# Segment maximum of two graph attention layers as one pipeline, with its chunk carries joined at the nodes

## The chip, the cores and the metric

The kernel runs on one core of a Trainium2 chip, in one launch. The metric is the device time of that launch in microseconds; lower is better. The core's engines are TensorE (PE; its weight loads are listed as PEld), VectorE (DVE), ScalarE (ACT), GpSimd (POOL) and SyncE (SP), which issues most DMA transfers. Indirect transfers, in which each partition names its own row of a DRAM table, are issued by GpSimd.

## The reference

Four graph layers with residuals run over 6,250 nodes with 256 features and 100,000 edges. Layers 0 and 1 are attention layers with 8 and 4 heads; only they are touched by the change. Of layer 0, cut to what matters:

```python
a_src = jnp.einsum('nhd,hd->nh', xh, att_src)      # one scalar per node and head
a_dst = jnp.einsum('nhd,hd->nh', xh, att_dst)
e = jax.nn.leaky_relu(a_src[src] + a_dst[dst], NEG_SLOPE)
m = jax.ops.segment_max(e, dst, num_segments=N)    # maximum over the edges of each node
e = jnp.exp(e - m[dst])
denom = jax.ops.segment_sum(e, dst, num_segments=N)
msg = xh[src] * (e / denom[dst])[:, :, None]
out = jax.ops.segment_sum(msg, dst, num_segments=N)
```

Layer 0 adds a self loop per node. Layer 1 does the same with 4 heads, the roles of `src` and `dst` exchanged, and without self loops. The segment maximum needs only `max(a_src[src])` per node, since the leaky ReLU rises throughout and `a_dst` is the same for all edges of a node.

## The kernel before

Edges are sorted by node into `ST` = 832 tiles of 128 slots. `gathered` holds one scalar per slot and head, `order.key` the node of a slot; both are laid out with the slot in a tile on the partitions (128) and the tile along the row (832). `NT` = 49 node tiles of 128 nodes hold the node side.

**Lookup (layer 1).** `look_up_scalars` fills `gathered`. It works in groups of 8 tiles, 104 in all. The first `pool_groups` groups are fetched by GpSimd, eight indirect gathers a group, from a small DRAM table. The others are made on the core: VectorE compares the low seven bits of each node number with 0 to 127 (`hot_lo`, 1,024 elements) and the high bits with 0 to 48 (`hot_hi`, 392 elements), PE turns `hot_lo`, ScalarE copies it (`hot_t`), PE multiplies it with the node scalars of all 49 tiles (`look`), and VectorE multiplies with `hot_hi` in four instructions (`masked`) and sums over the tiles. Both sides run at the same time, and the stage ends when both have ended. `hot_hi` and `hot_lo` have the eight tiles of the group innermost, and the product writes `masked` with the head outside the node tile while it reads with the head inside, so its writes jump.

**Segment maximum.** `segment_max` cuts the row of tiles into `C` chunks (16 in layer 0, 32 in layer 1), so that after a transpose the 128 partitions are chunk x head, and each partition runs along its slots in order: 6,656 columns in layer 0, 3,328 in layer 1. Its blocks run one after the other; a block ends on all engines before the next begins.

- Block 1: for each of the `TB` batches (52 or 26), VectorE stages 128 keys and 128 values (L1520), PE turns them (L1531), ScalarE copies both (L1540).
- Block 2: VectorE makes the row number of each node's last slot (L1586 to L1593), marks where the key changes (L1596, L1597), and scans along the row (L1601): running maximum, restarted at each new key. A node's slots may cross from one chunk to the next. So the first and last key and the last maximum of each chunk go to DRAM and come back with the chunks along the row (L1571, L1573); VectorE scans over the chunks, the carries go to DRAM and back (L1575, L1577), and the whole scan runs again with them as its start (L1615). Then each batch is copied, turned back and copied again (L1620, L1635, L1644), and SyncE stores all running maxima (L1579).
- Block 3: GpSimd gathers, for each node tile, the row of each node's last slot (L1652), 49 gathers.

**Node side.** `count_columns` turns the edge counts. `attention_nodes` replaces the maximum of nodes without edges, takes the leaky ReLU, and in layer 0 sets the accumulator to the self loop's message, for which it loads all rows (L1695) and multiplies them by their weights (L1726); in layer 1 it clears the accumulator (L1714). Then `gather_sum_attention` begins with its first index load (L1751). Each of these functions is a scope of its own: at its end its semaphores are cleared and all engines meet.

`Chain.step` counts each instruction up and waits for it before the next. `loop` unrolls the first rounds and runs the rest in a hardware loop.

Of the kernel before, what the change touches and what calls it, by code (L numbers as in the profile page):

```python
# [15 lines left out]
P = 128  # L16
# [7 lines left out]
U = 8  # L24
# [127 lines left out]
def column(hot, j, u):  # L152
    return hot[:, j, u // 2, :, u % 2]
# [1094 lines left out]
def look_up_scalars(nc, c, name, gather_idx, heads, small_dram, gathered, pool_groups):  # L1248
# [11 lines left out]
    with ExitStack() as ctx:  # L1260
# [7 lines left out]
        iotas = s.sb("iotas", [P, P, U], F16)  # L1268
        hot_hi = s.sb("hot_hi", [P, 2, NT, U], F16)
        hot_lo = s.sb("hot_lo", [P, 2, P, U], F16)  # L1270
# [10 lines left out]
        s_turn_passed = s.sem("turn_passed")  # L1281
        with nc.Block() as block:
# [38 lines left out]
            def _(pe):  # L1321
                def turn_hot(g, j):
                    pe.wait_ge(s_hot, 2 * g + 2)
                    wait(pe, s_hot_t, g - 1)
                    hold(pe, s_turn_passed)
                    for u in range(U):
                        mm = pe.transpose(turned_hot[:, j % 2, u, :], hot_lo[:, j % 2, :, u], c.ident16[:, :])
                    mm.then_inc(s_turn, 1)

                def lookup(g, j):  # L1330
                    pe.wait_ge(s_hot_t, g + 1)
                    for b in range(U // B):
                        wait(pe, s_mask, g * (U // B) + b - 1)
                        for i in range(B):
                            to = look[:, b % 2 * 2 + i // IN_BANK, i % IN_BANK * NT * H:(i % IN_BANK + 1) * NT * H]
                            mm = pe.matmul(to.rearrange("p (t h) -> p t h", h=H), hot_t[:, j % 2, b * B + i, :],
                                           c.att[:, :, 0:H], start=True, stop=True)
                        mm.then_inc(s_look, 1)

                def look_body(g, j):  # L1340
                    if started(g, 1):
                        lookup(g - 1, (j - 1) % 4)
                    turn_hot(g, j)
                groups4(pe, LG, look_body)
# [3 lines left out]
            def _(dve):  # L1348
# [7 lines left out]
                ch.step(dve.tensor_copy(iotas[:, :, :], c.iota[:, :].unsqueeze(2).to_broadcast([P, P, U])))  # L1356

                def one_hots(g, j):
                    wait(dve, s_turn, g - 1)
                    for digits, hot, n in ((hi, hot_hi, NT), (lo, hot_lo, P)):  # L1360
                        dve.tensor_tensor(hot[:, j % 2, :, :], iotas[:, 0:n, :],
                                          digits[:, bass.ds((g + FIRST) * U, U)].unsqueeze(1).to_broadcast([P, n, U]),
                                          ALU.is_equal).then_inc(s_hot, 1)
# [128 lines left out]
def segment_max(nc, c, name, order, heads, gathered, carry_dram, carry2_dram, rows_dram):  # L1492
# [4 lines left out]
    L = TB * P  # L1497
    with ExitStack() as ctx:
        s = Scope(nc, ctx, name)
        s_max = s.sem("max")  # L1500

        key_t = s.sb("key_t", [P, TB, P])
        val_t = s.sb("val_t", [P, TB, P])
        new_t = s.sb("new_t", [P, TB, P])
        stage = s.sb("stage", [P, 2, 2, C, heads])
        ps = s.psum("ps", [P, 8, 512])
        s_st, s_tr, s_cp = s.sem("st"), s.sem("tr"), s.sem("cp")
        by_chunk = [order.key[:, :].rearrange("p (c b) -> p b c", c=C).unsqueeze(3).to_broadcast([P, TB, C, heads]),
                    gathered[:, :, 0:heads].rearrange("p (c b) h -> p b c h", c=C)]

        def batches(eng, body):
            loop(eng, TB // 2, lambda i: [body(i * 2 + k, k) for k in range(2)])

        with nc.Block() as block:
            @block.vector
            def _(dve):
                def body(b, k):
                    wait(dve, s_tr, (b - 1) * 2)
                    for i in range(2):
                        dve.tensor_copy(stage[:, k, i, :, :], by_chunk[i][:, bass.ds(b, 1), :, :].squeeze(1)) \  # L1520
                            .then_inc(s_st, 1)
                batches(dve, body)

            @block.tensor
            def _(pe):
                def body(b, k):
                    pe.wait_ge(s_st, b * 2 + 2)
                    wait(pe, s_cp, (b - 1) * 2)
                    pe.wait_ge(c.ready, 5)
                    for i in range(2):  # L1530
                        pe.transpose(ps[:, 2 * k + i, 0:P], stage[:, k, i, :, :].rearrange("p c h -> p (c h)"), c.ident[:, :]) \  # L1531
                            .then_inc(s_tr, 1)
                batches(pe, body)

            @block.scalar
            def _(act):
                def body(b, k):
                    act.wait_ge(s_tr, b * 2 + 2)
                    for i, to in enumerate((key_t, val_t)):
                        act.copy(to[:, bass.ds(b, 1), :].rearrange("p a e -> p (a e)"), ps[:, 2 * k + i, 0:P]).then_inc(s_cp, 1)  # L1540
                batches(act, body)
                act.wait_ge(s_cp, 2 * TB)

        key_l = key_t[:, :, :].rearrange("p b e -> p (b e)")
        val_l = val_t[:, :, :].rearrange("p b e -> p (b e)")
# [845 lines left out]
```

## Time and profile before

| | us |
|---|---|
| median of three runs (8829.20 to 8839.24) | 8835.01 |
| the profiled execution's own time | 8837.92 |
| its span in the trace | 8836.2 |
| PE busy | 6005.6 (68%) |
| GpSimd busy | 5142.5 (58%) |
| VectorE busy | 4502.2 (51%) |
| ScalarE busy | 2099.7 (24%) |

No engine is busy throughout, since the stages have different limits. Times in the trace are counted from the span's start. A timeline row gives the start, the duration, the engine, the line and operation, what is written and read, and in brackets how long the engine was idle before it and what ended that. "PEq" and "issue" there mean that nothing but the instruction stream itself was waited for. The duration of GpSimd's DMA rows is that of their issue, not of the transfer.

### The profile page before, as it was taken

How to read it: one execution, taken by the hardware profiler on the slowest of the kernel's cores; microseconds unless marked ns; L12 is line 12 of the kernel's file. 1: busy time of each engine (PE TensorE's matmuls, PEld its weight loads, DVE VectorE, ACT ScalarE, POOL GpSimd, SP SyncE). 2: the span in 40 equal slices, each digit the busy share in tenths (PEclk: the TensorE clock that was granted, in tenths of full speed). 3: DMA queues.
4: the chain of work that ended last, by engine and by line, in shares of the span. 5: the costliest groups of instructions: out<-in, count | busy, mean ns of one | idle time of the engine just before them, and what ended most of it. 6: DMA issues, size and time to landing. Idle time of an engine off the chain costs nothing. (4 is left out here: it accounts for less than half of the span.)

```text
span 8836.2 us, 148418 instructions
## 1 busy us (share of the span) xinstructions
PE 6005.6 (68%) x31121; PEld 4375.4 (50%) x31121; DVE 4502.2 (51%) x11183; ACT 2099.7 (24%) x5318; POOL 5142.5 (58%) x5386
## 2 busy tenths in 40 slices
PE   6566666888338888557368888599965555555554
PEld 5455555777225666346246666244434444444443
DVE  7544444444436666569456666422235555455555
ACT  1112322222125555221145554112100000200000
POOL 2777757777157777227467777000037777277774
PEclk6767767555568888779678888799987777777776
DMA  2000010000134444210034444333333333333334
GB/s 71 2 3 15 15 17 8 8 8 8 25 92 106 107 106 107 41 33 4 10 81 105 105 105 102 90 154 154 145 122 103 104 103 104 72 104 103 104 103 99
DMA packets 606664, 651.17 MB, mean 74 GB/s; under 512 B 443176, under 2 KB 490868, under 8 KB 599540
## 3 DMA queue, kind: packets, MB, share of 16 engines
q0 software_dynamic: 224832, 444.22, 19.9%
q1 hardware_dynamic: 381748, 206.01, 7.9%
q8 instruction: 31, 0.51, 0.0%
q14 instruction: 53, 0.43, 0.0%
HBM read 465.72 MB, written 172.97 MB: 72 GB/s over the span
## 5 line engine op out<-in xcount | busy, mean ns | idle before, releaser
L1764 POOL DMA_INDIRECT sum_rows<-rows,sum_idx x3328 | 3161.8, 950 | 2265.4 <-DMA sum_idx<-c_by_dst_src_rel 986.7
L1829 PE MATMUL sum_ps<-sum_rows,sum_sel 128*128 128x256 f32 x3328 | 1216.2, 545 | 967.7 <-DMA sum_rows<-rows,sum_idx 967.7
L1829 PEld LDWEIGHTS sum_ps<-sum_rows,sum_sel 128*128 128x128 f32 x3328 | 932.6, 287 | 1251.7 <-issue 957.4
L1937 PE MATMUL sum_ps<-sum_rows,sum_sel 128*128 128x264 f32 (+1 forms) x3328 | 1248.9, 507 | 314.8 <-DVE layer_acc L1982 290.2
L1805 DVE TENSOR_TENSOR c_acc<-c_acc,sum_ps 128x256 f32 x1664 | 701.3, 421 | 1030.0 <-PE sum_ps L1829 891.1
L1937 PEld LDWEIGHTS sum_ps<-sum_rows,sum_sel 128*128 128x128 f32 x3328 | 683.5, 237 | 728.7 <-DVE layer_acc L1982 364.1
L388 POOL DMA_INDIRECT slots_by_dst<-place_stage,place_idx x832 | 813.2, 977 | 292.2 <-issue 252.1
L388 POOL DMA_INDIRECT slots_by_src<-place_stage,place_idx x784 | 763.6, 974 | 376.0 <-issue 234.5
L1974 DVE TENSOR_TENSOR sum_rows<-sum_rows 128x256 f32<-128x256 f32 x1664 | 702.2, 422 | 549.4 <-DMA sum_rows<-rows,sum_idx 548.4
L2225 PE MATMUL proj_ps<-proj_w,proj_h_t 128*128 128x512 f32 x1960 | 850.7, 594 | 0.1
L1982 DVE TENSOR_TENSOR layer_acc<-layer_acc,sum_ps 128x264 f32 (+1 forms) x1664 | 709.6, 426 | 255.5 <-issue 142.7
L2225 PEld LDWEIGHTS proj_ps<-proj_w,proj_h_t 128*128 128x128 f32 x1960 | 370.2, 191 | 446.2 <-issue 445.7
L269 DVE TENSOR_TENSOR place_rest<-place_ps,place_near 98x64 f16<-98x64 f32 x200 | 44.9, 225 | 1047.9 <-ACT place_near L372 1047.9
L1307 POOL DMA_INDIRECT look_ring<-small,look_idx x320 | 303.2, 947 | 382.9 <-DMA look_idx<-c_by_src_dst 285.7
L2171 DVE COPY proj_stage<-proj_ps 128x512 f32<-128x512 f32 x245 | 169.6, 692 | 668.5 <-PE proj_ps L2225 668.5
L1929 PEld LDWEIGHTS sum_ps<-sum_own,sum_sel_t 128*128 128x128 f32 x3328 | 394.8, 195 | 97.3 <-issue 94.1
L1929 PE MATMUL sum_ps<-sum_own,sum_sel_t 128*128 128x16 f32 (+1 forms) x3328 | 407.7, 261 | 23.5 <-ACT sum_sel_t L1893 9.2
L325 PE MATMUL place_ps<-place_hot_lo,place_hot_hi 128*98 128x512 f16 (+3 forms) x1616 | 402.3, 421 | 0.0
L325 PEld LDWEIGHTS place_ps<-place_hot_lo,place_hot_hi 128*98 128x98 f16 x1616 | 299.6, 191 | 150.9 <-issue 108.1
L321 PE MATMUL place_ps<-place_rest,c_ident 98*98 98x512 f16 x202 | 125.5, 621 | 351.0 <-DVE place_rest L269 351.0
L2171 ACT COPY proj_stage<-proj_ps 128x512 f32<-128x512 f32 x245 | 143.4, 585 | 701.2 <-PE proj_ps L2225 701.2
L1797 DVE TENSOR_SCALAR sum_sel<-c_iota,c_by_dst_row,c_by_dst_norm 128x128 f32<-128x128 f32 x832 | 301.5, 363 | 6.8 <-issue 5.8
(343 smaller groups left out, 9319.3 us busy)
## 6 DMA issues: line engine op xcount, KB each, us to landing
rows<-proj_stage SPq DMA_DIRECT2D x49, 2560.0 KB
sum_rows<-rows,sum_idx POOLq DMA_INDIRECT x3328
place_own<-layer_att SPq DMA_DIRECT2D x832, 4.0 KB
slots_by_dst<-place_stage,place_idx POOLq DMA_INDIRECT x832
slots_by_src<-place_stage,place_idx POOLq DMA_INDIRECT x784
sum_own<-layer_pair SPq DMA_DIRECT2D x416, 8.0 KB
sum_own<-layer_pair SPq DMA_DIRECT2D x416, 4.0 KB
rows<-place_rows SPq DMA_DIRECT2D x49, 128.0 KB
```

The lines of the kernel that those rows point to most:

```text
L325: mm = pe.matmul(self.prefix[:, u:U, :], column(self.hot_hi, j, u), column(self.hot_lo, j, u).unsqueeze(1).to_broadcast([P, U - u, LO]), s ...
L388: pool.indirect_dma_start(self.slots_dram, bass.IndirectOffsetOnAxis(ap=self.idx[:, j, u:u + 1], axis=0), self.stage[:, j, u, :], None).th ...
L1307: pool.indirect_dma_start(ring[:, j, u, :], None, small_dram, bass.IndirectOffsetOnAxis(ap=idx[:, j, u:u + 1], axis=0)) \
L1764: pool.indirect_dma_start(rows[:, j % 2, u, 0:D], None, table_dram, bass.IndirectOffsetOnAxis(ap=idx[:, j, u:u + 1], axis=0)).then_inc(s_g ...
L1805: dve.tensor_tensor(acc, acc, ps[:, u % BANKS, 0:D], ALU.add).then_inc(s_acc, 1)
L1829: pe.matmul(ps[:, u % BANKS, 0:D], sel[:, j % 2, u, :], rows[:, j % 2, u, :], start=True, stop=True).then_inc(s_agg, 1)
L1929: mm = pe.matmul(look[:, u, :], sel_t[:, u, :], own[:, j, u, :], start=True, stop=True)
L1937: pe.matmul(ps[:, BANK0 + u % BANKS, 0:W], sel[:, j, u, :], rows[:, j % 2, u, 0:W], start=True, stop=True).then_inc(s_agg, 1)
L1974: dve.tensor_tensor(r, r, rows[:, j % 2, u, D:W].unsqueeze(2).to_broadcast([P, H, D // H]), ALU.mult).then_inc(s_msg, 1)
L1982: dve.tensor_tensor(acc, acc, ps[:, BANK0 + u % BANKS, 0:W], ALU.add).then_inc(s_acc, 1)
L2171: copy(stage[:, k, m * 512:(m + 1) * 512], ps[:, 2 + m % RING, :]).then_inc(sem, 1)
L2225: mm = pe.matmul(ps[:, 2 + m % RING, :], h_t[:, k, half, :], w[:, half, m * 512:(m + 1) * 512], start=half == 0, stop=half == 1)
```

## The change

**Segment maximum.** The passes become one loop of steps, each of two batches (256 columns): ScalarE stages the keys and GpSimd the values, PE turns both, ScalarE copies them out of PSUM, VectorE compares, scales and scans 256 columns from the last column of the step before, PE turns the result back, and ScalarE copies it into `out`. There are 26 steps in layer 0 and 13 in layer 1. The row numbers and the edge counts are made ahead of the loop and turned by PE first; `count_columns` is no longer called for layers 0 and 1.

**Carries.** The second scan, the store and the reload of the carries are gone. The maxima go to DRAM as they are, without what a node had in earlier chunks. What a chunk's first node carries in is made into a candidate per chunk and head (`cand`), stored with the number of that node, and loaded by `attention_nodes` to all partitions. There VectorE compares every node with every chunk's first node, adds the candidates, reduces over the chunks, and takes the maximum with the gathered row.

**Node side.** The 49 gathers move into `attention_nodes`, into the same block as the accumulator's load, the candidates' work and layer 1's clearing of the accumulator, which now comes first on VectorE.

**Lookup of layer 1.** `hot_hi` has the node tile innermost, `hot_lo` pairs of tiles; the node scalars are copied once to head x node tile, so that `look`, `hot_hi` and `masked` all run along the node tile. `hot_lo` is made ahead of `hot_hi`, and PE waits for it alone. GpSimd gets 36 groups in place of 40, the rest 68 in place of 64.

The core of the diff:

```diff
@@ look_up_scalars
-        hot_hi = s.sb("hot_hi", [P, 2, NT, U], F16)
-        hot_lo = s.sb("hot_lo", [P, 2, P, U], F16)
+        table = s.sb("table", [P, H, NT])
+        hot_hi = s.sb("hot_hi", [P, 2, U, NT], F16)
+        hot_lo = s.sb("hot_lo", [P, 2, U // 2, P, 2], F16)
...
-                                    masked[:, t:t + IN_BANK, :, :].rearrange("p u h t -> p u t h"),
+                                    masked[:, t:t + IN_BANK, :, :],
                                     look[:, b % 2 * 2 + i, 0:IN_BANK * NT * H]
-                                    .rearrange("p (u t h) -> p u t h", u=IN_BANK, h=H),
-                                    hot_hi[:, j % 2, :, t:t + IN_BANK].rearrange("p t u -> p u t").unsqueeze(3)
-                                    .to_broadcast([P, IN_BANK, NT, H]), ALU.mult)
+                                    .rearrange("p (u h t) -> p u h t", u=IN_BANK, h=H),
+                                    hot_hi[:, j % 2, t:t + IN_BANK, :].unsqueeze(2)
+                                    .to_broadcast([P, IN_BANK, H, NT]), ALU.mult)
@@ segment_max: GpSimd, ScalarE and VectorE of one step i, buffer k
+                    wait(pool, s_in, i - 1)
+                    pool.tensor_copy(val_s[:, k, :, :, :], val_by_b[:, bass.ds(i * 2, 2), :, :]).then_inc(s_val, 1)
...
+                    wait(act, s_in, i - 1)
+                    act.copy(key_s[:, k, :, :, :], key_by_b[:, bass.ds(i * 2, 2), :, :]).then_inc(s_key, 1)
...
+                    act.wait_ge(s_in, i + 1)
+                    act.copy(key_t[:, bass.ds(i * W, W)], ps[:, k, 0:W]).then_inc(s_kept, 1)
+                    wait(act, s_run, i - 1)
+                    act.copy(val_t[:, k, :], ps[:, 2 + k, 0:W]).then_inc(s_kept, 1)
...
+                    dve.wait_ge(s_kept, 2 * i + 2)
+                    wait(dve, s_run, i)
+                    dve.tensor_tensor(new_t[:, a:W], key_t[:, bass.ds(i * W + a, W - a)],
+                                      key_t[:, bass.ds(i * W + a - 1, W - a)], ALU.not_equal).then_inc(s_new, 1)
+                    dve.wait_ge(s_new, 2 * i + 1)
+                    dve.tensor_scalar(new_t[:, a:W], new_t[:, a:W], -BIG, None, ALU.mult).then_inc(s_new, 1)
+                    dve.wait_ge(s_new, 2 * i + 2)
+                    wait(dve, s_back, i - 1)
+                    dve.tensor_tensor_scan(run_t[:, k, :], new_t[:, :], val_t[:, k, :],
+                                           low[:, 0:1] if first else run_t[:, 1 - k, W - 1:W],
+                                           ALU.add, ALU.max).then_inc(s_run, 1)
@@ attention_nodes: GpSimd and VectorE
+                pool.iota(node[:, :], pattern=[[P, NT]], base=0, channel_multiplier=1).then_inc(s_node, 1)
+                for t in range(NT):
+                    pool.indirect_dma_start(c.seg_max[:, t, 0:H], None, rows_dram,
+                                            bass.IndirectOffsetOnAxis(ap=row_idx[:, t:t + 1], axis=0)).then_inc(s_max, 16)
...
+                for i, t in enumerate(range(0, NT, 7)):
+                    dve.tensor_tensor(some[:, :, :, :], gap[:, t:t + 7, :].unsqueeze(2).to_broadcast([P, 7, H, C]),
+                                      cand[:, :, :].unsqueeze(1).to_broadcast([P, 7, H, C]), ALU.add).then_inc(s_some, 1)
+                    dve.wait_ge(s_some, 2 * i + 1)
+                    dve.tensor_reduce(before[:, t:t + 7, :], some[:, :, :, :], AX.X, ALU.max).then_inc(s_some, 1)
+                    dve.wait_ge(s_some, 2 * i + 2)
+                dve.wait_ge(s_max, 16 * NT)
+                ch.step(dve.tensor_tensor(before[:, :, :], before[:, :, :], c.seg_max[:, :, 0:H], ALU.max))
```

What this moves in the program. First VectorE, in the second half of layer 0's segment maximum; a scan is listed here as SCALAR_TENSOR_TENSOR, and `max_` names are tiles of `segment_max`. Before:

```order
L1596 TENSOR_TENSOR max_new_t<-max_key_t 128x6655
L1597 TENSOR_SCALAR max_new_t<-max_new_t 128x6655
L1598 MEMSET max_new_t 128x1
L1599 COPY max_ends<-max_key_t 128x1
L1600 COPY max_ends<-max_key_t 128x1
L1601 SCALAR_TENSOR_TENSOR max_key_t<-max_new_t,max_val_t 128x6656
L1602 COPY max_ends<-max_key_t 128x1
```

One pass over all columns each. After, on the same engine, the loop's body with two steps and what follows it:

```order
L1655 TENSOR_TENSOR max_new_t<-max_key_t 128x256
L1657 REGISTER_ALU
L1658 TENSOR_SCALAR max_new_t<-max_new_t 128x256
L1661 SCALAR_TENSOR_TENSOR max_run_t<-max_new_t,max_run_t,max_val_t 128x256
L63 REGISTER_ALU
L63 COMPARE_AND_BRANCH
L1666 COPY max_ends<-max_run_t 128x1
L1667 COPY max_ends<-max_key_t 128x1
L1668 COPY max_ends<-max_key_t 128x1
L1670 TENSOR_TENSOR max_cont<-max_ch_in 8x15
```

The three passes have become a compare, a scale and a scan of 256 columns per step, and no second scan follows the work on the chunk ends.

Next GpSimd, from the end of the edge sort to layer 0's aggregation (`rows` are its feature rows). Before:

```order
L791 IOTA back_dst_iota_t 49x832
L1016 UNCONDITIONAL_BRANCH
L78 ISA
L1649 UNCONDITIONAL_BRANCH
L1652 DMA layer_seg_max<-maxima,max_row_idx 128x8 x49
L1648 UNCONDITIONAL_BRANCH
L78 ISA x3
L1868 UNCONDITIONAL_BRANCH
L1764 DMA sum_rows<-rows,sum_idx 128x256 x32
```

After, on GpSimd again (`val_s` are the staged values, the first six copies are unrolled):

```order
L1601 COPY max_val_s<-layer_gathered 128x256
L63 REGISTER_ALU
L63 COMPARE_AND_BRANCH
L1550 UNCONDITIONAL_BRANCH
L78 ISA
L1734 UNCONDITIONAL_BRANCH
L1736 IOTA nodes_node 128x49
L1738 DMA layer_seg_max<-maxima,layer_row_idx 128x8 x49
L1725 UNCONDITIONAL_BRANCH
L78 ISA
L1926 UNCONDITIONAL_BRANCH
```

GpSimd, idle through the segment maximum before, now stages one value copy a step, and its gathers have moved past a scope's end (L78) into the block of the node work.

Last VectorE in layer 1's lookup, one group ahead of the hardware loop. Before:

```order
L1361 TENSOR_TENSOR look_hot_hi<-look_iotas,look_hi 128x392
L1361 TENSOR_TENSOR look_hot_lo<-look_iotas,look_lo 128x1024
L1375 TENSOR_TENSOR look_masked<-look_ps,look_hot_hi 128x2x49x4 x4
L1383 TENSOR_REDUCE layer_gathered<-look_masked 128x32
L1361 TENSOR_TENSOR look_hot_hi<-look_iotas,look_hi 128x392
L1361 TENSOR_TENSOR look_hot_lo<-look_iotas,look_lo 128x1024
```

After, on VectorE again:

```order
L1366 TENSOR_TENSOR look_hot_lo<-look_iota_lo,look_lo 128x1024
L1370 TENSOR_TENSOR look_hot_hi<-look_iota_hi,look_hi 128x392
L1383 TENSOR_TENSOR look_masked<-look_ps,look_hot_hi 128x392 x4
L1391 TENSOR_REDUCE layer_gathered<-look_masked 128x32
L1366 TENSOR_TENSOR look_hot_lo<-look_iota_lo,look_lo 128x1024
L1370 TENSOR_TENSOR look_hot_hi<-look_iota_hi,look_hi 128x392
```

The number of instructions a group is the same; the two one-hots have changed places, and the four multiplies write 392 elements in one run each, where they wrote 2 x 49 x 4.

## Rows read from the trace of the kernel before

**Rows 1.** the stretches: times, busy us (instructions) of PE, PEld, DVE, ACT, POOL, PEclk, DMA, GB/s

```profile
2315.78:2446.71 130.93, 46.14 (x157) 27.16 (x157) 73.18 (x182) 35.09 (x156) 0.00 (x0) 0.50 0.06 26
2446.71:2552.12 105.41, 0.31 (x1) 0.18 (x1) 19.69 (x20) 1.81 (x2) 46.27 (x49) 0.50 0.24 63
3902.00:4266.50 364.50, 258.12 (x1536) 236.57 (x1536) 349.74 (x448) 64.77 (x64) 275.82 (x292) 0.91 0.09 4
4266.50:4305.80 39.30, 0.00 (x0) 0.00 (x0) 0.00 (x0) 0.00 (x0) 26.52 (x29) 0.50 0.09 3
4305.81:4381.54 75.73, 23.29 (x79) 13.60 (x79) 38.90 (x104) 17.54 (x78) 0.00 (x0) 0.50 0.06 23
4381.54:4467.16 85.62, 0.31 (x1) 0.18 (x1) 12.98 (x9) 0.00 (x0) 46.25 (x49) 0.50 0.06 1
```

**Rows 2.** timeline, layer 0's segment maximum: start, duration, engine, line, operation, idle before

```profile
2353.57 0.28 DVE L1586 TENSOR_TENSOR max_last_slot<-c_by_dst_start,c_by_dst_count 49x128 f32<-49x128 f32 x1 [1.93 <-PEq L1514]
...
2355.53 7.09 DVE L1596 TENSOR_TENSOR max_new_t<-max_key_t 128x6655 f32<-128x6655 f32 x1
...
2366.82 14.02 DVE L1601 TENSOR_TENSOR_SCAN max_key_t<-max_new_t,max_val_t 128x6656 f32<-128x6656 f32 x1
...
2381.06 0.35 SPq L1571 DMA_DIRECT2D ends<-max_ends  x1
2383.66 0.27 SPq L1573 DMA_DIRECT2D max_ch_in<-ends  x1
2386.54 0.17 DVE L1604 TENSOR_TENSOR max_cont<-max_ch_in 8x15 f32<-8x15 f32 x1 [5.51 <-DMA max_ch_in<-ends]
...
2436.29 0.34 SPq L1579 DMA_DIRECT2D maxima<-max_val_t  x1
2446.71 0.98 POOL L1652 DMA_INDIRECT layer_seg_max<-maxima,max_row_idx  x1 [172.63 <-PEq L1648]
```

**Rows 3.** timeline, from layer 0's last gather to the aggregation

```profile
2506.67 0.94 POOL L1652 DMA_INDIRECT layer_seg_max<-maxima,max_row_idx  x1 [0.30 <-issue]
...
2514.75 0.21 DVE L1676 COPY c_degree<-count_ps 128x49 f32<-128x49 f32 x1 [79.42 <-PE count_ps L1671]
...
2515.90 0.19 DVE L1702 TENSOR_SCALAR nodes_has<-c_degree 128x49 f32<-128x49 f32 x1 [0.93 <-PEq L79]
2516.12 0.57 DVE L1703 TENSOR_TENSOR nodes_m<-layer_seg_max,nodes_has 128x392 f32<-128x392 f32 x1
...
2521.55 0.53 ACT L1734 ACTIVATE nodes_weight<-nodes_z 128x392 f32<-128x392 f32 x1 [4.41 <-DVE nodes_z L1720]
2536.79 0.56 DVE L1723 COPY layer_acc<-nodes_weight 128x392 f32<-128x392 f32 x1 [15.27 <-DMA layer_acc<-rows]
2537.39 13.64 DVE L1726 TENSOR_TENSOR layer_acc<-layer_acc,nodes_weight 128x1792 f32<-128x1792 f32 x7
2552.12 0.51 SPq L1751 DMA_DIRECT2D sum_idx<-c_by_dst_src  x1
```

**Rows 4.** timeline, layer 1: its store, its first gather, its memset

```profile
4375.10 0.34 SPq L1579 DMA_DIRECT2D maxima<-max_val_t  x1
4381.54 0.94 POOL L1652 DMA_INDIRECT layer_seg_max<-maxima,max_row_idx  x1 [79.98 <-PEq L1648]
...
4455.59 10.68 DVE L1714 MEMSET layer_acc<- 128x12740 f32 x1 [2.72 <-issue]
```

**Rows 5.** timeline, layer 1's lookup: one-hot, four multiplies, GpSimd's last gather

```profile
4245.10 0.68 DVE L1361 TENSOR_TENSOR look_hot_lo<-look_iotas,look_lo 128x1024 f16<-128x1024 f16 x1
4245.70 2.85 DVE L1375 TENSOR_TENSOR look_masked<-look_ps,look_hot_hi 128x392 f32<-128x392 f32 x4
...
4300.61 0.94 POOL L1307 DMA_INDIRECT look_ring<-small,look_idx  x1 [0.30 <-issue]
```

**Rows 6.** groups by form, GpSimd and ScalarE: calls, busy us, mean ns, idle before

```profile
L112 POOL TENSOR_SCALAR_AFFINE_SELECT c_ident<-c_ident 128x128 f32<-128x128 f32 x1 | 0.3, 282 | 0.0
...
L1191 ACT COPY proj_rows<-proj_ps 128x256 f32<-128x256 f32 x49 | 18.3, 373 | 19.5 <-PE proj_ps L1217 18.4 <-DMA rows<-proj_rows 0.6
```

More of the change, by code:

```diff
@@ L1489, in _, with step_pairs, pair, segment_max @@
                 node_tiles(dve, keep)
-def segment_max(nc, c, name, order, heads, gathered, carry_dram, carry2_dram, rows_dram):
+def step_pairs(eng, count, body):
+    def pair(i):
+        body(2 * i, 0)
+        body(2 * i + 1, 1)
+    loop(eng, count // 2, pair, peel=3)
+    if count % 2:
+        body(count - 1, 0)
+def segment_max(nc, c, name, order, heads, gathered, ends_dram, cand_dram, rows_dram, row_idx):
     C = P // heads
     TB = ST // C
-    L = TB * P
+    STEPS = TB // 2
+    W = 2 * P
+    assert TB % 2 == 0
@@ L1511, in batches @@
[L1511 to L1542, printed above, removed]
@@ new lines, in segment_max @@
+        low = s.sb("low", [P, 1])
+        ps = s.psum("ps", [P, 8, 512])
+        key_by_b = order.key[:, :].rearrange("p (c b) -> p b c", c=C).unsqueeze(3).to_broadcast([P, TB, C, heads])
+        val_by_b = gathered[:, :, 0:heads].rearrange("p (c b) h -> p b c h", c=C)
+        s_in, s_kept, s_new, s_run, s_back, s_out, s_rows = (
+            s.sem(x) for x in ("in", "kept", "new", "run", "back", "out", "rows"))
+        s_key, s_val = s.sem("key"), s.sem("val")
+        s_slot, s_row, s_ends, s_chain, s_dma, s_cand, s_passed = (
+            s.sem(x) for x in ("slot", "row", "ends", "chain", "dma", "cand", "passed"))
@@ L1600, in _ @@
-                ch.step(dve.tensor_copy(ends[:, 1:2], key_l[:, L - 1:L]))
-                ch.step(dve.tensor_tensor_scan(key_l, new_l, val_l, -BIG, ALU.add, ALU.max))
-                dve.tensor_copy(ends[:, 2:3], key_l[:, L - 1:L]).then_inc(s_e, 1)
-                dve.wait_ge(s_d, 32)
+                                         in1=tile_f[:, :], op0=ALU.mult, op1=ALU.add).then_inc(s_slot, 1)
+                ch.step(dve.memset(low[:, :], -BIG))
+                ch.step(dve.memset(new_t[:, 0:1], 0.0))
@@ L1638, in _ @@
-            @block.scalar
-            def _(act):
-                act.wait_ge(s_f, 1)
-                def body(b, k):
-                    act.wait_ge(s_t2, b + 1)
-                    act.copy(back_e[:, bass.ds(b, 1), :, :].squeeze(1),
-                             ps[:, k, 0:P].rearrange("p (c h) -> p c h", c=C)).then_inc(s_c2, 1)
-                batches(act, body)
-        with nc.Block() as block:
-            @block.gpsimd
-            def _(pool):
-                for t in range(NT):
-                    pool.indirect_dma_start(c.seg_max[:, t, 0:heads], None, rows_dram,
-                                            bass.IndirectOffsetOnAxis(ap=row_idx[:, t:t + 1], axis=0)).then_inc(s_max, 16)
-                pool.wait_ge(s_max, 16 * NT)
+                ch.step(dve.tensor_scalar(cont[:, :], cont[:, :], 1.0, BIG, ALU.subtract, ALU.mult))
@@ L1657, in quarters @@
+                ch.step(dve.memset(cand[:, 0, 0:1], -BIG))
+                ch.step(dve.tensor_tensor(cand[:, 0, 1:C], run[:, 0:C - 1], cont[:, 1:C], ALU.add))
+                dve.tensor_copy(cand[:, 1, :], ch_in[:, :, 0]).then_inc(s_cand, 1)
+                dve.wait_ge(s_cand, 1)
 def quarters(g, j, each, more=0):
@@ L1689, in attention_nodes @@
         weight = s.sb("weight", [P, NT, H])
+        node = s.sb("node", [P, NT], I32)
+        cand = s.sb("cand", [P, H, C])
+        first = s.sb("first", [P, C])
+        gap = s.sb("gap", [P, NT, C])
+        some = s.sb("some", [P, 7, H, C])
+        before = s.sb("before", [P, NT, H])
         s_x, s_v, s_z, s_w, s_end = (s.sem(a) for a in ("x", "v", "z", "w", "end"))
+        s_node, s_cand, s_max, s_some, s_zero = (s.sem(a) for a in ("node", "cand", "max", "some", "zero"))
         with nc.Block() as block:
@@ L1713, in _ @@
                 if not loops:
[L1714 to L1715 removed]
+                    dve.wait_ge(s_zero, 1)
                     return
```

200 lines of the change are left out of this document (120 added, 80 removed).

## The prediction

> **What bounds the kernel now.** I read the stretches first [rows 1]. Four of them hold the segment maximum and the node work of the two attention layers: 130.9 and 105.4 us in layer 0, 75.7 and 85.6 us in layer 1. In none of them is an engine busy for more than 56% (73.2 of 130.9 us): the time is a chain of steps, not one engine's work. The third and fourth row are layer 1's lookup. There VectorE is busy 349.7 of 364.5 us, and then 39.3 us follow in which only GpSimd works, so GpSimd's 40 groups of gathers end the stage and VectorE's 64 groups end 39 us before it.
>
> The timeline of layer 0 [rows 2, 3] shows the chain step by step. Transposing takes from 2315.78 (the stretch's begin) to 2353.57. VectorE then makes the row numbers, two passes over 6,656 columns and a scan of 14.02 us. A round trip over DRAM follows (2381.06 to 2386.54), a second one with a second scan, the turn back, the store at 2436.29, and only at 2446.71 the first of 49 gathers. These end at 2507.6, VectorE starts at 2514.75, and then waits 15.27 us for the load of the accumulator, which was issued only then. Layer 1 is the same chain with half the columns, and ends in a memset of 10.68 us after the gathers, with 2.72 us of idle time ahead of it [rows 4].
>
> **The loop that replaces the passes.** A step is now two batches (256 columns). It asks VectorE for a compare, a scale and a scan, each waiting for the one before; PE for six transposes, ScalarE for four copies, GpSimd for one copy. There are 26 steps in layer 0 and 13 in layer 1. VectorE's price per column comes from the long forms [rows 2]: the compare 7.09 us / 6,655 = 1.07 ns, the scan 14.02 / 6,656 = 2.11 ns. To both I add 0.15 us that a short operation costs whatever its size (a 49-column one takes 0.19 us [rows 3], of which 0.05 are its columns). So the compare is 0.27 + 0.15 = 0.42, the scan 0.54 + 0.15 = 0.69. The scale lies between the 0.19 of 49 columns and the 0.42 of the compare; I take 0.30. Three gaps of 0.03 (2515.90 + 0.19 to 2516.12 [rows 3]) make 1.5 us. Loop counters and computed waits are in no row of this kind, and I add 0.1: **1.6 us a step**. Low end: a scale of 0.19 and no gaps, 1.3.
>
> The others must stay under it. ScalarE copies 256 columns out of PSUM in 0.37 us [rows 6]; I take its staging copy out of SBUF alike, so four are 1.5 in sum if none overlaps its neighbour, and they hang on each other only through PE. GpSimd's copy has no row. The nearest is its select on 128 columns at 0.28 us [rows 6]; doubled that is 0.56 for 256 columns, and as GpSimd's fixed part is in it twice, I take 0.4. It runs two steps ahead in its own buffers, so I let it cost nothing; the high end is that it stops VectorE, 1.6 + 0.56 = 2.2 us.
>
> Before the loop: the seven operations on node slots, 2353.57 to 2355.53 [rows 2], now come first and PE waits for them, 2.0 us. Then the first turn and its two copies, bounded by the old loop's pace, 37.8 us for 26 round trips = 1.45 us, and 2 x 0.37: together 4.2 us. Layer 0's last scan therefore ends at 2315.8 + 4.2 + 26 x 1.6 = 2361.6.
>
> **From the last scan to the first gather.** Three small copies, 0.5. The ends go to DRAM and the reload is issued 2.6 us later (2381.06 to 2383.66), 0.3 for that issue. Then SyncE issues the store of all maxima, which by then are turned back. From that issue to the first gather it was 10.4 us (2436.29 to 2446.71 [rows 2]); a further scope's end and an iota on GpSimd ahead of the gathers add 0.8. Sum 14.6: first gather at **2376.2**, 70.5 us earlier. The candidates' store is queued behind the maxima on SyncE; it is ready at 0.5 + 5.5 (2381.06 to 2386.54) + 2 for ten small operations = 8.0 after the scan, so in layer 0 the store hides it. In layer 1 the store needs 6.4 us (4375.10 to 4381.54 [rows 4]), so maxima would allow a gather after 10.6; the candidates after 8.0 + 2.6 + 0.8 = 11.4 are late by 0.8. Layer 1: 4.2 + 13 x 1.6 + 11.4 = 36.4 in place of 75.7 [rows 1], gain **39.3**.
>
> **Beside the gathers.** The 49 gathers stay as they are: 60.9 us (2446.71 to 2507.61). What is put beside them: nine broadcast loads and the accumulator's load on SyncE, on VectorE a compare and a scale over 784 (1,568) columns and seven pairs over 896 columns. At 1.07 ns a column and 0.15 each that is 17.5 us (20 and the memset's 10.7 in layer 1). All of it has 60 us of cover; without the cover it would be 17.5 and 31. After the gathers VectorE waits for their landing. It lies between 0 and 6.8 us behind the last (2507.61 to the PE work ahead of 2514.75); as a scope's end is 1.1 (2551.03 to 2552.12), I take 5.7. Then one more operation of 0.6, the old chain from 2515.90 to ScalarE's exponential at 2521.55 (5.65), that 0.6, the copy 0.6, the seven products 13.64 and the scope's end 1.1. From first gather to the aggregation: 60.9 + 5.7 + 0.6 + 5.65 + 0.6 + 0.6 + 13.64 + 1.1 = 88.8 against 105.4 [rows 1]: gain **16.6**, which is the 15.27 of idle time [rows 3] and the separate counting stage less the new operation. In layer 1 the memset and its idle time go (13.4), the counting stage (about 1.9), and 0.4 is added: gain **14.9**.
>
> **The lookup.** Four groups go from GpSimd to VectorE and PE. GpSimd's pace is 0.94 + 0.31 = 1.25 us a gather [rows 5], so 32 gathers are **40.0** us, if the other side is done in time: 68 groups in 288 x 1.25 = 360 us, 5.29 us a group, where 64 took 364.5, 5.70 a group. Four multiplies take 2.85 us now [rows 5], 0.71 each. An operation of the same 392 elements with contiguous writes takes 0.57 [rows 3], so 2.28 if they don't overlap; 392 x 1.07 ns = 0.42 each, 1.68, if only their columns count. The new one-hot of the node tile reads its digit with stride 0; for it I allow up to 0.57, in place of the 0.26 that 392 elements take at the pace of the 1,024-element one-hot (0.68 [rows 5]), so +0.15 to 0.3. That makes 5.70 - (0.57 to 1.17) + (0.15 to 0.3) = 4.7 to 5.4 us a group, 320 to 367 us. The middle is under 360, so I take the 40; the high end gives 33.
>
> **Sum.** 70.5 + 16.6 + 39.3 + 14.9 + 40.0 = 181.3. The profiled execution took 8837.9 us, 2.9 above the median of the three runs, so 8837.9 - 181.3 - 2.9 = **8654 us**.
>
> **Rivals.** (A) GpSimd's copy and VectorE's steps exclude each other: GpSimd has no copy out of SBUF beside VectorE in this trace, so nothing speaks against it. Each step is then longer by the copy, 0.4: 39 x 0.4 = 15.6, giving 8670 (0.56 a copy: 8676). The Trainium skill, "SBUF — State Buffer", Who interferes with whom, says that a Vector instruction with two SBUF inputs and a GpSimd instruction that reads SBUF hold one shared pair of ports in turn, each for its whole length. The compare and the scan both have two SBUF inputs, so by that rule this rival is the case; no run here shows it yet. (B) The multiplies don't get faster, as PSUM and not the order of writing sets their pace. VectorE then needs 68 x 5.70 = 388 us from 3902, ends at 4290, and the next stage starts 1 us later in place of 4305.8: gain 15 of the 40, giving 8679. For it speaks that PSUM is read either way; against it that 1.8 ns an element (0.71 / 392) is slower than the 1.07 of the long contiguous compare. (C) The loop is not VectorE's: copy, turn, copy, scan, turn back and copy wait for each other over two buffers only, and a step takes two old round trips, 2.9 us. 39 x 1.3 = 51, giving 8705. (D) The end on the other side: GpSimd's copy, with its 16 or 32 short runs a batch, is the loop's pace. The gains are eaten if a step takes 1.6 + 181 / 39 = 6.2 us; at 7 us the time is 8865. GpSimd's 0.28 for 128 columns speaks against twenty times that.
>
> **Chances.** Forecast (8640 to 8663) 0.52, A (8664 to 8676) 0.25, B (8677 to 8690) 0.10, C (up to 8730) 0.08, D 0.02; 0.03 for steps of 1.3 us or a store that is waited for less, 12 us and more below the forecast. The range that holds eight in ten is 8632 to 8700: below, the low step (39 x 0.3 = 12) and 10 for the landing and the scopes' ends; above, A and B and most of what lies between B and C. About 0.2% (18 us) is what a measurement of this kernel can tell from no change. Faster by more than that: 0.96; within it: 0.02; slower: 0.02.
>
> **What would show it.** The scans of 256 columns in the trace: ends 1.6 us apart (right), 2.0 with VectorE idle while GpSimd copies (A), or VectorE waiting for ScalarE or PE (C). First gathers 60 us and 36 us after the stretches begin. No idle time of VectorE behind the load of the accumulator. In the lookup the multiplies 0.45 to 0.57 us apart, GpSimd's last gather 40 us earlier and VectorE's last reduction ahead of it; if that reduction ends the stage, the 40 is wrong. The forecast is wrong as a whole if the gathers themselves slow down beside VectorE's work, from 1.25 us each: every 0.1 us costs 98 x 0.1 = 10 us.

## The result, and the profile after

The changed kernel takes 8710.67 us (median of four runs, 8707.04 to 8716.27) against 8835.48 for the kernel before beside it: 124.8 us less, a ratio of 0.986 with a 95% interval of 0.9848 to 0.9873. The forecast was 8654, with 8632 to 8700 as its range. The direction was right, the size was not: 56 of 181 us are missing.

The profiled execution took 8716.27 us, its span is 8714.5. The stretches that answer to [rows 1], in the same columns: layer 0 to its first gather and on to the aggregation, the lookup while VectorE works and after it, layer 1 to its first gather and on.

```profile
2338.95:2407.28 68.33, 42.37 (x158) 26.99 (x158) 43.94 (x102) 32.76 (x105) 12.33 (x28) 0.53 0.12 50
2407.28:2494.79 87.51, 0.00 (x0) 0.00 (x0) 36.83 (x36) 1.08 (x2) 49.41 (x49) 0.50 0.29 77
3850.00:4183.67 333.67, 238.16 (x1619) 209.17 (x1618) 321.75 (x472) 67.81 (x67) 255.66 (x257) 1.00 0.08 4
4183.67:4226.68 43.01, 0.00 (x0) 0.00 (x0) 0.00 (x0) 0.00 (x0) 26.06 (x28) 0.50 0.06 3
4226.68:4266.54 39.86, 21.63 (x80) 13.90 (x80) 24.49 (x63) 16.22 (x52) 5.70 (x14) 0.50 0.10 43
4266.54:4345.12 78.58, 0.00 (x0) 0.00 (x0) 30.99 (x25) 0.00 (x0) 58.61 (x49) 0.50 0.06 3
```

The first row also says what nobody had in the sum: layer 0's segment maximum begins at 2338.95, where it began at 2315.78. Ahead of it stands the edge sort, the same lines in both kernels. The balance:

| part | gain forecast | gain in the trace |
|---|---|---|
| edge sort, not touched | 0 | 2315.78 - 2338.95 = -23.2 |
| layer 0 to the first gather | 70.5 | 130.93 - 68.33 = 62.6 |
| layer 0, gathers to aggregation | 16.6 | 105.41 - 87.51 = 17.9 |
| lookup, from its first row to the next stage | 40.0 | 407.1 - 385.1 = 22.0 |
| layer 1 to the first gather | 39.3 | 75.73 - 39.86 = 35.9 |
| layer 1, gathers to aggregation | 14.9 | 85.62 - 78.58 = 7.0 |
| sum | 181.3 | 122.2 (the spans differ by 121.7) |

The path through layer 0 that answers to [rows 2, 3], timeline of the kernel after:

```profile
2343.51 0.42 DVE L1655 TENSOR_TENSOR max_new_t<-max_key_t 128x255 f32<-128x255 f32 x1 [1.33 <-ACT max_val_t L1614]
...
2390.71 0.75 DVE L1661 TENSOR_TENSOR_SCAN max_run_t<-max_new_t,max_run_t,max_val_t 128x256 f32<-128x256 f32 x1
...
2394.37 0.34 SPq L1558 DMA_DIRECT2D maxima<-max_out  x1
...
2407.28 1.01 POOL L1738 DMA_INDIRECT layer_seg_max<-maxima,layer_row_idx  x1 [0.55 <-issue]
...
2472.79 0.57 DVE L1760 TENSOR_TENSOR nodes_before<-nodes_before,layer_seg_max 128x392 f32<-128x392 f32 x1 [41.10 <-DMA layer_seg_max<-maxima,layer_row_idx]
...
2494.79 0.51 SPq L1809 DMA_DIRECT2D sum_idx<-c_by_dst_src  x1
```

The fill took 4.6 us (forecast 4.2), 26 steps 47.9 (41.6), the way to the first gather 15.8 (14.6), and the wait for the accumulator's load is gone.

### The profile page after: what moved, and what is told of

The parts are those of the page before. It is cut to its first block and busy times, and to the rows that moved or that the text cites. A ratio compares the mean times of both kernels' runs of the same rounds, so it can differ in the third digit from the quotient of the medians.

```text
span 8714.5 us, 147478 instructions
## 1 busy us (share of the span) xinstructions
PE 5897.7 (68%) x31217; PEld 4269.9 (49%) x31217; DVE 4466.8 (51%) x11124; ACT 2090.5 (24%) x5244; POOL 5189.0 (60%) x5395
## 5 line engine op out<-in xcount | busy, mean ns | idle before, releaser
L321 PE MATMUL place_ps<-place_rest,c_ident 98*98 98x512 f16 x202 | 124.8, 618 | 437.9 <-DVE place_rest L269 432.0
L1978 PE MATMUL sum_ps<-c_ident,sum_sel 128*128 128x128 f32 x1664 | 237.5, 290 | 199.7 <-ACT sum_sel L1940 199.7
L1978 PEld LDWEIGHTS sum_ps<-c_ident,sum_sel 128*128 128x128 f32 x1664 | 220.5, 155 | 235.1 <-ACT sum_sel L1940 200.5
```

Source lines behind the costliest of these rows:

```text
L1978: mm = pe.transpose(tr[:, u, :], sel[:, j, u, :], c.ident[:, :])
```

## Experiments

**Which half of the change slows the edge sort and the lookup.** Each half alone: the kernel before with the new lookup and 36 groups, and the changed kernel with the old lookup and 40.

> The kernel before with the new lookup alone (layout, order of the one-hots, 36 groups for GpSimd). Theory 1, GpSimd's gathers are held by VectorE's one-hots: the lookup stage, 407 us before and 385 in the changed kernel, is 385 again, with gathers of 0.99 to 1.00 us in the mean against 0.95, and GpSimd still ends it. Theory 2, the slower gathers come from elsewhere in the changed kernel: mean 0.95 and a stage of 367. On the 23 us that the edge sort ahead of the change became longer: if they come from the lookup part, layer 0's segment maximum begins at 2339; if from the segment maximum or the node side, at 2316. Time by theory 1 and no loss in the edge sort: 8835 - 22 = 8813; with that loss 8836.

> The changed kernel with the old lookup and its 40 groups. The lookup stage should take 407 us as before, with gathers of 0.95 us. The two segment maxima and node parts should give what they gave in the changed kernel, 62.6 + 17.9 in layer 0 and 35.9 + 7.0 in layer 1, together 123. On the 23 us in the edge sort: if they come from this part, layer 0's segment maximum begins at 2339 and the time is 8835 - 123 + 23 = 8735; if not, 2316 and 8712.

The lookup alone: 8807.62 us, ratio 0.9969 (0.9956 to 0.9981). Its gathers are 1.297 us apart, mean 992 ns, and the stage takes 384.4 us: theory 1. The edge sort's scatters (GpSimd's indirect stores to `slots_by_src` and `slots_by_dst`) stay at 975 and 980 ns in the mean. The other half alone: 8735.12 us, ratio 0.9887 (0.9871 to 0.9904). Its scatters take 995 and 986 ns, and the lookup's gathers 956 in the mean. So the loss in the edge sort belongs to the segment maximum and node side, though these run later, and the slow gathers to the new lookup.

**What slows the edge sort.** Three kernels: one GpSimd instruction on two columns added to the kernel before ahead of each layer's gathers, of two kinds, and GpSimd's copy taken out of the changed kernel. Each was run once.

```diff
@@ before_copy (kernel before, segment_max, GpSimd ahead of its gathers)
+                pool.tensor_copy(small_copy[:, 0, :], gathered[:, 0:2, 0]).then_inc(s_small, 1)
+                pool.wait_ge(s_small, 1)
@@ before_scalar: the same place
+                pool.tensor_scalar(small_copy[:, 0, :], gathered[:, 0:2, 0], 1.0, None, ALU.mult).then_inc(s_small, 1)
@@ stage_act (kernel after): GpSimd's block is gone, ScalarE's stage gets
+                    act.copy(val_s[:, k, :, :, :], val_by_b[:, bass.ds(i * 2, 2), :, :]).then_inc(s_val, 1)
```

> The kernel before, with one copy of two columns on GpSimd ahead of each layer's 49 gathers and nothing else. In the runs so far GpSimd's scatters of the edge sort, code that the change does not touch, took 974 and 977 ns in the mean without the new segment maximum and 994 and 986 ns with it, 23 us in all. Theory 1, the copy in GpSimd's program is what makes them slower: 990 and 985 ns, the place of layer 0's segment maximum moves from 2316 to some 2338, and the time grows by 20 to 25 us, 8855. Theory 2, it is something else of the new part (its semaphores, tiles, DRAM tensors, the moved gathers): 974 and 977 ns, and the time stays at 8833.

> The changed kernel with the staging of the values moved from GpSimd to ScalarE, so that GpSimd has no copy left. Theory 1 on the edge sort (GpSimd's copy in the program slows its scatters): they are back at 974 and 977 ns, the segment maximum of layer 0 begins at 2316 in place of 2339. Theory 2: 994 and 986, begin at 2339. The loop itself: ScalarE then makes five copies of 0.37 to 0.43 us a step, 2.0 us, so that a step takes 2.0 to 2.1 us instead of 1.85, 4 to 6 us more in layer 0 and 2 to 3 in layer 1. Time by theory 1 about 8697, by theory 2 about 8718.

> The kernel before with one GpSimd instruction of another kind on two columns ahead of each layer's gathers, a product with one, where a copy of the same two columns made the edge sort 21.5 us longer. Theory 1, any arithmetic on GpSimd's vector lanes in the program slows its scatters: 990 and 985 ns, the segment maximum of layer 0 begins near 2337. Theory 2, only the copy does: 974 and 977 ns, begin near 2316, and the time stays at 8834.

The scatters by tile: count, shortest/median/longest in ns, first and last start. The kernel before, after, before_copy, before_scalar and stage_act in turn:

```profile
L388 POOL DMA_INDIRECT slots_by_src<-place_stage,place_idx x784: 954/958/1373, 144.5 to 1145.8; - x196
```
```profile
L388 POOL DMA_INDIRECT slots_by_src<-place_stage,place_idx x784: 965/969/1377, 144.4 to 1161.0; - x196
```
```profile
L388 POOL DMA_INDIRECT slots_by_src<-place_stage,place_idx x784: 965/969/1369, 145.0 to 1162.0; - x196
```
```profile
L388 POOL DMA_INDIRECT slots_by_src<-place_stage,place_idx x784: 965/969/1821, 145.6 to 1163.3; - x196
```
```profile
L388 POOL DMA_INDIRECT slots_by_src<-place_stage,place_idx x784: 954/958/1728, 145.3 to 1147.4; - x196
```

The median scatter, and the shortest too, is 11 ns longer in a program in which GpSimd has such a copy or product, even one of 0.18 us that starts after the last scatter has ended. With the copy of two columns the segment maximum begins at 2337.32, with the product at 2338.72, and the times are 8848.17 and 8856.71 against 8834.65 and 8831.17 beside them. By the scatters and the begin, theory 1 holds for both instructions. In the one run with the copy only 13.5 of its 21.5 us are left at the end, where 20 to 25 were expected: later stages, which the copy does not touch, took less. Without GpSimd's copy the changed kernel takes 8690.41 and begins the segment maximum near 2320; it keeps the tiles and semaphores that the change added, so these are not the cause. Over all kernels of this document the segment maximum begins at 2315.8 to 2320.5 without such an instruction and at 2337.2 to 2342.5 with it. 11 ns on 784 + 832 scatters are 17.8 us; the rest of the 23 lies mostly in more scatters of over 1.05 us early in the sort (55 in place of 35 between 110 and 610 us). The gathers' median does not move: 944 ns before, after and with the copy. What in the program makes the difference was not tried.

stage_act's expectation for the loop failed to the good side: five copies on ScalarE left the step at 1.79 us, under the 1.84 with GpSimd, since the copies overlap.

**What sets the step.** The last two edits: GpSimd's copy cut to two columns, so that the maxima leave out the other values, and the loop written out. Each was run once.

```diff
@@ tiny_stage (kernel after), GpSimd, from the third step on
-                    pool.tensor_copy(val_s[:, k, :, :, :], val_by_b[:, bass.ds(i * 2, 2), :, :]).then_inc(s_val, 1)
+                        pool.tensor_copy(val_s[:, k, :, 0, 0], val_by_b[:, bass.ds(i * 2, 2), 0, 0]).then_inc(s_val, 1)
@@ unrolled (kernel after), step_pairs
-    loop(eng, count // 2, pair, peel=3)
-    if count % 2:
-        body(count - 1, 0)
+    for i in range(count):
+        body(i, i % 2)
```

> The changed kernel, in which GpSimd copies two columns of each step's values instead of 256 after the first two steps: the maxima are then wrong, the loop's instructions and waits stay. Theory 1, GpSimd's copy and VectorE's compare and scan hold each other: steps of 1.84 us fall to 1.5 to 1.65, the last scan of layer 0 ends 45 to 48 us after the stretch begins in place of 52.5, and the compares are all 0.42 us. Theory 2, the step waits for ScalarE and PE: it stays at 1.8 to 1.85 and the scan ends at 52 again.

> The changed kernel with the loop over the steps written out in both layers, so that no step counts in registers. Without GpSimd's full copies the first, unrolled steps took 1.64 us and those in the hardware loop 1.79 to 1.88, with 0.25 us of VectorE's idle time ahead of each compare. Theory 1, that idle time is the price of the computed waits: steps of 1.7 to 1.75 us throughout, the last scan of layer 0 ends 48 to 50 us after the stretch begins in place of 52.5, layer 1's 26.5 in place of 28.0. Theory 2, the steps in the loop are slower since ScalarE or PE has fallen behind by then: still 1.85.

First the kernel after, timeline of GpSimd and VectorE in a written-out step, then of VectorE in the hardware loop:

```profile
2348.65 0.40 POOL L1601 COPY max_val_s<-layer_gathered 128x256 f32 x1 [1.47 <-PE max_ps L1578]
2348.68 0.65 DVE L1655 TENSOR_TENSOR max_new_t<-max_key_t 128x256 f32<-128x256 f32 x1
...
2383.39 0.75 DVE L1661 TENSOR_TENSOR_SCAN max_run_t<-max_new_t,max_run_t,max_val_t 128x256 f32<-128x256 f32 x1
...
2384.39 0.43 DVE L1655 TENSOR_TENSOR max_new_t<-max_key_t 128x256 f32 x1 [0.25 <-DVE max_run_t L1661]
...
2384.85 0.29 DVE L1658 TENSOR_SCALAR max_new_t<-max_new_t 128x256 f32<-128x256 f32 x1
...
2385.26 0.75 DVE L1661 TENSOR_TENSOR_SCAN max_run_t<-max_new_t,max_run_t,max_val_t 128x256 f32<-128x256 f32 x1
```

A compare that meets GpSimd's copy takes 0.65 us instead of 0.43, but only six of layer 0's 26 are lengthened. In the hardware loop VectorE waits 0.25 us for its own scan of the step before (0.10 in a written-out step). There a copy falls into that wait, or begins inside a compare: then the copy takes 0.56 us or more instead of 0.40, and the scale behind the compare 0.37 instead of 0.29, as nine do. tiny_stage's first steps take 1.64 us, those in its loop 1.79 to 1.88, and its last scan ends 51.0 us after the begin, 52.5 in the kernel after: neither theory, since the copy is worth 0.06 a step (the longer compares sum to 0.7 us, the longer scales to 0.7). unrolled: 1.72 us a step, end after 49.1 and 26.6 us, theory 1. With the staging on ScalarE and the loop written out (the last kernel below) it is 1.646 us. So a step is 1.65 us of VectorE's chain, 0.1 to 0.15 of the hardware loop, and 0.06 to 0.08 of GpSimd's copy. Yet unrolled's one run took 8724.38 us, 13.7 more than the changed kernel: in its profile the stretch from layer 0's aggregation to the lookup is 3.7 us longer, and what follows layer 1's node work 10.2. Why was not tried.

**The gather of 10.46 us in layer 1.** ScalarE clears the accumulator.

```diff
@@ clear_act (kernel after), attention_nodes
-                if not loops:
-                    dve.memset(c.acc[:, :, 0:D + H], 0.0).then_inc(s_zero, 1)
@@ ScalarE, without loops
+                    act.mul(c.acc[:, :, 0:D], c.x[:, :, :], 0.0).then_inc(s_zero, 1)
+                    act.mul(c.acc[:, :, D:D + H], c.att[:, :, 0:H], 0.0).then_inc(s_zero, 1)
```

> The changed kernel, in which ScalarE clears layer 1's accumulator (a product with zero, 12,740 columns) in place of VectorE's memset. Theory 1, the memset holds GpSimd's gathers: the gather of 10.46 us is gone, all 49 take 60.9 to 65 us, and from the first gather to the aggregation it is 69 us in place of 78.6. Theory 2, the gather of 10.46 us waits for something else that stands there (the broadcast loads, the first compare of 1,568 columns): it stays, shorter by at most 2 us. Theory 3, any engine that fills the accumulator slows the gathers: as long as before or longer, with ScalarE's 13 us.

The kernel after:

```profile
4268.58 10.68 DVE L1744 MEMSET layer_acc<- 128x12740 f32 x1 [5.93 <-issue]
4269.08 0.94 POOL L1738 DMA_INDIRECT layer_seg_max<-maxima,layer_row_idx  x1 [0.30 <-issue]
4270.33 0.94 POOL L1738 DMA_INDIRECT layer_seg_max<-maxima,layer_row_idx  x1 [0.30 <-issue]
4271.57 10.46 POOL L1738 DMA_INDIRECT layer_seg_max<-maxima,layer_row_idx  x1 [0.30 <-issue]
4279.18 1.73 DVE L1750 TENSOR_TENSOR nodes_gap<-nodes_node,nodes_first 128x1568 f32<-128x1568 int32 x1
4280.94 0.98 DVE L1752 TENSOR_SCALAR nodes_gap<-nodes_gap 128x1568 f32<-128x1568 f32 x1
```

clear_act:

```profile
4262.38 10.66 ACT L1792 ACTIVATE layer_acc<-c_x 128x12544 f32<-128x12544 f32 x1 [9.10 <-PEq L79]
...
4266.83 0.94 POOL L1738 DMA_INDIRECT layer_seg_max<-maxima,layer_row_idx  x1 [0.30 <-issue]
4267.22 1.79 DVE L1748 TENSOR_TENSOR nodes_gap<-nodes_node,nodes_first 128x1568 f32<-128x1568 int32 x1 [7.95 <-DMA nodes_first<-cands]
4268.08 2.06 POOL L1738 DMA_INDIRECT layer_seg_max<-maxima,layer_row_idx  x1 [0.30 <-issue]
```

The third gather in the memset is held to 4282.03, 0.11 us after the end of the scale (L1752), which follows the memset and the compare without a gap. On ScalarE the same clearing takes as long and holds none; the 2.06 that is left belongs to the compare and the scale. The 49 gathers take 64.9 us in place of 73.2, and the aggregation begins 70.1 us after the first gather in place of 78.6: theory 1. The one run took 8701.01 us. The Trainium skill, "SBUF — State Buffer", A bandwidth-pool intuition that's wrong (but worth ruling out), gives about 115 ns from the end of a VectorE instruction that had the shared port to the end of the GpSimd transfer that it held; the 0.11 here agrees. Behind an instruction with two operands in SBUF the rest is 0.82, as the lookup shows.

**The lookup.** The counting numbers of the one-hots in PSUM; 32 groups for GpSimd.

```diff
@@ iota_psum (kernel after), look_up_scalars
-        iota_hi = s.sb("iota_hi", [P, NT], F16)
-        iota_lo = s.sb("iota_lo", [P, P, 2], F16)
+        iotas = s.psum("iotas", [P, 512])
+        iota_lo = iotas[:, 0:2 * P].rearrange("p (e w) -> p e w", w=2)
+        iota_hi = iotas[:, 2 * P:2 * P + NT]
@@ groups32 (kernel after)
-                    look_up_scalars(nc, c, "look1", idx, heads, small, gathered, pool_groups=36)
+                    look_up_scalars(nc, c, "look1", idx, heads, small, gathered, pool_groups=32)
```

> The changed kernel with the counting numbers that the lookup's one-hots are compared with kept in PSUM instead of SBUF, as 32-bit numbers, so that each one-hot reads one operand from SBUF and one from PSUM. Theory 1, a gather is held by a VectorE instruction whose two operands are both in SBUF: no gather over 1.0 us is left beside the one-hots, the mean falls from 0.995 to 0.95 us, the pace from 1.30 to 1.25, and GpSimd's 288 gathers take 360 us in place of 374. The one-hot of 1,024 elements should get slower, up to 1.2 us from 0.68, which VectorE's side can bear, 68 x 5.4 = 367 us at most. Theory 2, the gathers are held by VectorE's writes or by the order of the one-hots: 0.99 us as before.

> The changed kernel with 32 groups for GpSimd and 72 for VectorE. In the changed kernel VectorE's side took 4.89 us a group and ended 34 us before GpSimd, whose gathers were 1.30 us apart. Theory, both sides keep their pace: GpSimd needs 256 x 1.30 = 333 us, VectorE 6 + 72 x 4.89 = 358 us and ends the stage, 14 to 18 us earlier than the 385 of the changed kernel. Rival, VectorE's groups get slower where GpSimd works beside them all the time, or the stage's end of 8.7 us after the last gather hangs on something else: gain under 10 us.

The kernel after, one group of VectorE's beside GpSimd:

```profile
3934.00 0.68 DVE L1366 TENSOR_TENSOR look_hot_lo<-look_iota_lo,look_lo 128x1024 f16<-128x1024 f16 x1
3934.04 1.46 POOL L1309 DMA_INDIRECT look_ring<-small,look_idx  x1 [0.30 <-issue]
3934.60 0.56 DVE L1370 TENSOR_TENSOR look_hot_hi<-look_iota_hi,look_hi 128x392 f16<-128x392 f16 x1
3935.08 1.97 DVE L1383 TENSOR_TENSOR look_masked<-look_ps,look_hot_hi 128x392 f32<-128x392 f32 x4
3935.80 0.94 POOL L1309 DMA_INDIRECT look_ring<-small,look_idx  x1 [0.30 <-issue]
3937.05 0.95 POOL L1309 DMA_INDIRECT look_ring<-small,look_idx  x1 [0.30 <-issue]
3937.20 1.79 DVE L1391 TENSOR_REDUCE layer_gathered<-look_masked 128x1568 f32 x1
```

Groups of the same 320 us, the kernel after and then iota_psum:

```profile
L1309 POOL DMA_INDIRECT look_ring<-small,look_idx x247 | 246.8, 999 | 75.3 <-issue 75.3
```
```profile
L1310 POOL DMA_INDIRECT look_ring<-small,look_idx x257 | 242.5, 943 | 78.3 <-issue 78.3
```

A gather that begins just inside a one-hot ends 0.82 us after the one-hot (3934.04 + 1.46 - 3934.68); one beside the multiplies, which read PSUM, or beside the reduction, which has one operand, takes 0.94. With one operand of the one-hot in PSUM no gather is held: longest 961 ns, pace 1.248, 359 us for all. That is theory 1. (VectorE pays for it, 1.22 us for the 1,024 elements, and ends the stage at 378 us; the one run's time is 8705.63.) The 32-bit numbers also made the large one-hot slower, but neither its speed nor the 16-bit type is what holds: the one-hot of 392 elements took 0.56 us in both kernels and held gathers only with both operands in SBUF, and so do 32-bit additions, here of layer 0's candidates in the kernel after:

```profile
2420.49 1.09 DVE L1754 TENSOR_TENSOR nodes_some<-nodes_gap,nodes_cand 128x896 f32<-128x896 f32 x1
2420.72 1.69 POOL L1738 DMA_INDIRECT layer_seg_max<-maxima,layer_row_idx  x1 [0.30 <-issue]
```

In the kernel before, the gathers that fell on the large one-hot mostly began from 0.06 us ahead of its start to 0.02 behind it, or in its last 0.13 us, and were not held: 3 of 320 took over 1 us, after the change 34 of 288. Who is first decides. The Trainium skill, "SBUF — State Buffer", Who interferes with whom, has the same lock, but infers that an instruction with two SBUF operands leaves the issue of DMAs alone, since that needs the write side. Indirect gathers are held here, and the measurement decides.

groups32: VectorE ends the stage after 363.6 us, 21.5 less than the 385.1, more than expected; the one run's time is 8686.28. Where GpSimd ends the new lookup, the next stage begins 8.7 us after the last gather has ended, where VectorE ends it 0.9 after the last reduction. With the old lookup it was 4.3 after the last gather. Why it became 4.5 longer was not tried.

**Together.** stage_act, clear_act and groups32 in one kernel, without and with the loops written out.

> The changed kernel with three edits together: the values staged by ScalarE, layer 1's accumulator cleared by ScalarE, 32 groups for GpSimd. They act in different stretches, so their gains should add: 18 to 20 us in the edge sort and 4 in the two loops, 8.5 beside layer 1's gathers, 21.5 in the lookup, 52 to 54 in sum: 8710.7 - 53 = 8658, ratio to the kernel before 0.980. Rival, the gains overlap (the clearing on ScalarE or the staging there shifts something else): 8670 to 8680.

> The kernel of the three edits with the loop over the steps written out as well. Theory 1, the written-out steps take 1.64 us, as the first five do, in place of 1.83 in the hardware loop: 21 x 0.19 = 4 us in layer 0 and 1.3 in layer 1, so about 5 us under the other. Theory 2, the longer program costs elsewhere what it saves: in the changed kernel with written-out loops the stages behind the segment maxima took 13 us more in the one profiled run; then it is equal or up to 8 us slower.

8660.58 us (five runs, 8659.44 to 8664.76), ratio 0.9808 (0.9794 to 0.9821); written out 8659.04 (8656.80 to 8660.83), ratio 0.9804 (0.9791 to 0.9818). Both are 50 us and more under the changed kernel's time, and gain 46 and 47 us more than it over the kernel before beside each, where 52 to 54 were the sum of the single gains. Written out, layers 0 and 1 gain 4.3 and 1.2 us in the profile, and the stages behind layer 1 are 3.2 longer, so no difference in time can be told.

## Why the prediction was wrong, step by step

- **The order of the terms held.** Second scan, carries, turning in batches, the wait for the accumulator, the separate counting stage and the late memset are gone, and each stretch got shorter. Layer 0 from the first gather came to 87.5 us, forecast 88.8: the gathers took 64.0 where 60.9 stood, as five of them were held beside the compare and the additions, the landing 1.5 where 5.7 stood. The two misses have opposite signs, so this sum came near by luck.
- **"It runs two steps ahead in its own buffers, so I let it cost nothing" failed, and not where the rival looked.** Rival A's lock is there, a compare of 0.65 us shows it, but costs 0.06 to 0.08 us a step and not 0.4, as most copies miss the compares or come second. The copy's real price stood outside the loop, on 1,616 scatters ahead of it: some 18 to 23 us, the largest single miss. The sum had no term for code that is not touched.
- **The step of 1.6 us was mis-sized**: 1.84 in layer 0, 1.81 in layer 1, together 9 us. Compare (0.43) and scale (0.29) were right; the scan took 0.75, not 0.69, and "loop counters and computed waits" cost VectorE 0.25 ahead of most compares where I added 0.1, and in every second step of the loop 0.12 passed between scale and scan where 0.03 stood. Rival C, ScalarE or PE as the limit, was not the case: with five copies on ScalarE the step got no longer (1.79).
- **"The 49 gathers stay as they are" failed.** In layer 1 the memset that was put beside them held one for 10.46 us. The 49 took 73.2 us where 60.9 stood, 12.3 more; 4.5 came back behind the last one, so 7.9 of the 14.9 us were lost. I had asked whether the moved work has cover, not what it does to its cover.
- **The lookup's 40 us were the gathers' pace, 1.25 us.** VectorE's side came as forecast, 4.89 us a group between 4.7 and 5.4, the multiplies 0.47 apart, so rival B fell. But the new one-hots held gathers, 1.30 us each: 288 x 0.047 = 13.5 us, and 4.5 at the stage's end. The text named this mechanism, slower gathers beside VectorE's work, but gave it no chance, left it out of the range, and priced it for the 98 gathers of the node side alone, not for the lookup's 288.
- **Rival D** was not the case: GpSimd's copy takes 0.40 us, 0.7 at most, of a step of 1.84.

The missing 59 us by the profile: 23.2 edge sort, 18.0 lookup, 11.3 ahead of the first gathers, 7.9 memset, less 1.3 gained in layer 0.

## What to carry to other kernels

When work is moved beside transfers that GpSimd issues, ask of each VectorE instruction whether it has two operands in SBUF, or clears or scales a large tile there: here such instructions held gathers that began inside them (1.69 us in place of 0.94 beside an addition, 10.46 beside the memset), while a reduction, a multiply with PSUM or the same clearing on ScalarE did not. A balance between two engines that was set with the old pace of either has to be set again from the new one, by the trace. And compare the stages ahead of a change too: that they run the same lines does not make them take the same time.

## What was not expected of the hardware

- A GpSimd copy of two columns, 0.18 us, ahead of each layer's gathers made the program's 1,616 scatters 11 ns longer (954 to 965 ns at the least, 958 to 969 in the median), though all of them run ahead of it; a product did the same, and the memsets, iotas and selects, which both kernels have, do not. The gathers keep their 944.
- The memset of 10.68 us let two gathers pass and held the third. What the two had that the third had not was not tried.
